# Two transpose places in the front and a last stage entered without a common barrier, in an attention and quantised feed-forward layer

## The edit

The front: `h1t` and `psT` get a second place each (the second `h1t` lies over the buffers for squares, the second `psT` over `psN`; neither of these is in use in the front), tiles below 16 alternate between them, and the copies into `h1fm` of the odd tiles below 16 go to VectorE. ScalarE normalises tile i as soon as tile i - 2 has been turned. The first load of the value weights waits for the second x tile and no longer for the third.

The last stage: the barrier `stage_end` is taken out, and each engine waits only for what it reads or overwrites. The output bias row `obr` gets a place of its own and is loaded during attention; the residual tiles are loaded once the last attention matmul is done. The sum over the last step's exponentials (`accb`) goes to `psS[2]`, issued behind the first quarter of output tile 0. Output tile 1 goes to `psF`, tiles 0 and 2 to 15 to `psY`. The transpose of the first quantised tile stands in output tile 2, behind its third quarter, and no longer behind output tile 1.

```diff
+def h_buf(i):
+    return i % 2 if i < 16 else 0
...
-    sq = [A1(nc.sbuf_tensor("sq%d" % i, [128, 512], BF16)) for i in range(4)]
+    sqs = A1(nc.sbuf_tensor("sqs", [128, 2048], BF16))
+    sq = [sqs[:, k * 512:(k + 1) * 512] for k in range(4)]
...
+    h1t = [st1x.enter_context(nc.sbuf_tensor("h1t", [128, 2048], BF16)), sqs]
...
-    psT = ps1.enter_context(nc.psum_tensor("psT", [128, 2048], BF16))
-    psN = [ps1.enter_context(nc.psum_tensor("psN0", [128, 512], F32)),
-           ps1.enter_context(nc.psum_tensor("psN1", [128, 512], F32))]
+    psT = [ps1.enter_context(nc.psum_tensor("psT0", [128, 2048], BF16)),
+           ps1.enter_context(nc.psum_tensor("psT1", [128, 2048], BF16))]
     ps1.close()
+    ps1n = ExitStack()
+    ps1n.enter_context(nc.psum_tensor("psT_", [128, 2048], BF16))
+    psN = [ps1n.enter_context(nc.psum_tensor("psN0", [128, 512], F32)),
+           ps1n.enter_context(nc.psum_tensor("psN1", [128, 512], F32))]
+    ps1n.close()
...
+    def wait_moved(e, i):
+        if i < 16 and i % 2:
+            e.wait_ge(h1t_dv, i // 2 + 1)
+        else:
+            e.wait_ge(h1t_ev, i // 2 + 1 if i < 16 else i - 7)
...
-        e.wait_ge(stage_end, 3)
+        e.wait_ge(den_ok, NT)
         e.dma_start(bqB[:], bqh.broadcast_to([128, 2048])).then_inc(bq_ld, 16)
         for i in range(1, 16):
             if i % 4 == 0:
                 e.wait_ge(ctx_st[i // 4], 256)
-            if i >= 2:
+            if i == 1:
+                e.wait_ge(pv_mm, NG * NT)
+            else:
                 e.wait_ge(out_mm, 4 * (i - 1))
             load_ctx(i)
...
-        e.wait_ge(x_ld[2], 16)
+        e.wait_ge(x_ld[1], 16)
...
         load_wo(3)
+        e.dma_start(obr[0:128:32, :], obrow_d.rearrange("o (r f) -> (o r) f", r=4)).then_inc(ob_ld, 16)
         e.wait_ge(pv_mm, 4 * NG * 15)
         e.wait_ge(kern_q, 16)
         load_wo(0)
         load_wo(1)
         load_wo(2)
-        e.wait_ge(stage_end, 3)
-        e.dma_start(obr[0:128:32, :], obrow_d.rearrange("o (r f) -> (o r) f", r=4)).then_inc(ob_ld, 16)
+        e.wait_ge(pv_mm, NG * NT)
         for i in range(16):
             if i >= 4:
                 e.wait_ge(out_ok, i - 3)
...
-            if i >= 1:
-                e.wait_ge(h1t_ev, i)
+            b = h_buf(i)
+            if i >= 17:
+                wait_moved(e, i - 1)
+            elif i >= 2:
+                wait_moved(e, i - 2)
             for dc in range(DC):
-                tr = e.transpose(psT[:, dc * 128:(dc + 1) * 128], h1t[:, dc * 128:(dc + 1) * 128], ident[:])
+                tr = e.transpose(psT[b][:, dc * 128:(dc + 1) * 128], h1t[b][:, dc * 128:(dc + 1) * 128], ident[:])
             tr.then_inc(h1t_mm, 1)
...
             values(n - k)
-        e.wait_ge(den_ok, NT)
-        e.matmul(psS[0][:, 0:512], onesm[:], accb[:], start=True, stop=True).then_inc(den_mm, 1)
-        e.drain().then_inc(stage_end, 1)
-        e.wait_ge(stage_end, 3)
+        def turn_quantised(j):
+            e.wait_ge(q_ok, j + 1)
+            if j == 0:
+                e.wait_ge(t_ok, 2)
+            else:
+                e.wait_ge(z_ev, 4 * (j - 1) + 2)
+            for dc in range(DC):
+                tr = e.transpose(psQ[:, dc * 128:(dc + 1) * 128], xq[:, dc * 128:(dc + 1) * 128], ident[:])
+                if dc % 8 == 7:
+                    tr.then_inc(xqt_mm, 1)
         e.wait_ge(ob_ld, 16)
         for i in range(18):
             if i < 16:
                 e.wait_ge(ct_ld[i % 2], 16 * (i // 2 + 1))
-                if i >= 1:
-                    e.wait_ge(t_ok, i)
+                if i == 1:
+                    e.wait_ge(ctx_ev, NT)
+                elif i >= 2:
+                    e.wait_ge(t_ok, 1 if i == 2 else i)
+                ps = psF if i == 1 else psY
                 for fg in range(4):
                     r = 32 * fg
-                    e.matmul(psY[:, fg * 512:(fg + 1) * 512], onesm[r:r + 1, :], obr[r:r + 1, :],
+                    e.matmul(ps[:, fg * 512:(fg + 1) * 512], onesm[r:r + 1, :], obr[r:r + 1, :],
                              start=True, stop=False, tile_position=(r, 0))
                 for fg in range(4):
                     e.wait_ge(wo_ld[fg], 16)
                     for dc in range(DC):
-                        mm = e.matmul(psY[:, fg * 512:(fg + 1) * 512], ctxt[i % 2][:, dc * 128:(dc + 1) * 128],
+                        mm = e.matmul(ps[:, fg * 512:(fg + 1) * 512], ctxt[i % 2][:, dc * 128:(dc + 1) * 128],
                                       wob[fg][:, dc * 512:(dc + 1) * 512], start=False, stop=(dc == DC - 1))
                     mm.then_inc(out_mm, 1)
+                    if i == 0 and fg == 0:
+                        e.wait_ge(den_ok, NT)
+                        e.matmul(psS[2][:, 0:512], onesm[:], accb[:], start=True, stop=True).then_inc(den_mm, 1)
+                    if i == 2 and fg == 2:
+                        turn_quantised(0)
             if i >= 2:
                 j = i - 2
                 e.wait_ge(xqt_ev, 2 * (j + 1))
...
-            if 1 <= i <= 16:
-                e.wait_ge(q_ok, i)
-                if i >= 2:
-                    e.wait_ge(z_ev, 4 * (i - 2) + 2)
-                for dc in range(DC):
-                    tr = e.transpose(psQ[:, dc * 128:(dc + 1) * 128], xq[:, dc * 128:(dc + 1) * 128], ident[:])
-                    if dc % 8 == 7:
-                        tr.then_inc(xqt_mm, 1)
+            if 2 <= i <= 16:
+                turn_quantised(i - 1)
...
-        for t in range(6):
-            layer_norm(t)
+        h1fm_v = h1fm[:].rearrange("p (c t) -> p c t", c=16)
+        def move_h1(i):
+            v.wait_ge(h1t_mm, i + 1)
+            v.tensor_copy(h1fm_v[:, :, i * 128:(i + 1) * 128],
+                          psT[h_buf(i)][:].rearrange("p (c t) -> p c t", c=16)).then_inc(h1t_dv, 1)
+        layer_norm(0)
+        layer_norm(1)
+        layer_norm(2)
+        move_h1(1)
+        layer_norm(3)
+        move_h1(3)
+        layer_norm(4)
+        layer_norm(5)
         v.wait_ge(bv_ld, 16)
         for t in range(16):
             if t == 2:
                 layer_norm(6)
+            if t >= 4 and t % 2 == 0:
+                move_h1(t + 1)
...
         v.wait_ge(den_mm, NT)
-        v.reciprocal(rdB[(NT - 1) % 2][:], psS[0][:, 0:512])
+        v.reciprocal(rdB[(NT - 1) % 2][:], psS[2][:, 0:512])
...
-        v.drain().then_inc(stage_end, 1)
-        v.wait_ge(stage_end, 3)
...
-        v.wait_ge(bq_ld, 16)
...
-                stats(bnO, psY, c)
+                stats(bnO, psF if i == 1 else psY, c)
...
+                if j == 0 and c == 0:
+                    v.wait_ge(bq_ld, 16)
...
-            s.activation(h1fm_v[:, :, i * 128:(i + 1) * 128], psT[:].rearrange("p (c t) -> p c t", c=16),
-                         AF.Copy).then_inc(h1t_ev, 1)
+            s.activation(h1fm_v[:, :, i * 128:(i + 1) * 128],
+                         psT[h_buf(i)][:].rearrange("p (c t) -> p c t", c=16), AF.Copy).then_inc(h1t_ev, 1)
...
-            if i >= 16:
+            if i >= 17:
...
-            if i >= 1:
+            if 2 <= i <= 16:
+                s.wait_ge(h1t_mm, i - 1)
+            elif i >= 17:
                 s.wait_ge(h1t_mm, i)
             if i < 32:
-                s.activation(h1t[:], xs[x_buf(i)], AF.Identity, bias=rs[:, 1:2], scale=rs[:, 0:1]).then_inc(ln1_s, 1)
-            if 1 <= i < 16:
+                s.activation(h1t[h_buf(i)][:], xs[x_buf(i)], AF.Identity, bias=rs[:, 1:2], scale=rs[:, 0:1]).then_inc(ln1_s, 1)
+            if 1 <= i < 17 and i % 2:
                 move_h1(i - 1)
...
-        s.drain().then_inc(stage_end, 1)
-        s.wait_ge(stage_end, 3)
...
-                s.activation(xc[:], psY[:], AF.Identity, bias=nm[:, 0:1], scale=rstd2[:, 0:1]).then_inc(t_ok, 1)
+                s.activation(xc[:], (psF if i == 1 else psY)[:], AF.Identity, bias=nm[:, 0:1], scale=rstd2[:, 0:1]).then_inc(t_ok, 1)
```

More of the change, by code:

```diff
@@ L96, in pair @@
         return [sem(name + "0"), sem(name + "1")]
-    stage_end = sem("stage_end")
     bias_ld, fb_ld = sem("bias_ld"), sem("fb_ld")
@@ L106, in build_program @@
     ln1_v, ln1_s, ident_ok = sem("ln1_v"), sem("ln1_s"), sem("ident_ok")
-    h1t_mm, h1t_ev = sem("h1t_mm"), sem("h1t_ev")
+    h1t_mm, h1t_ev, h1t_dv = sem("h1t_mm"), sem("h1t_ev"), sem("h1t_dv")
     w_ld = pair("w_ld")
@@ L169, in build_program @@
            st1x.enter_context(nc.sbuf_tensor("xst1", [128, 2048], F32))]
-    h1t = st1x.enter_context(nc.sbuf_tensor("h1t", [128, 2048], BF16))
+    h1t = [st1x.enter_context(nc.sbuf_tensor("h1t", [128, 2048], BF16)), sqs]
     st1x.close()
@@ L211, in build_program @@
     ctxt0 = A3(nc.sbuf_tensor("ctxt0", [128, 2048], BF16))
+    obr = A3(nc.sbuf_tensor("obr", [128, 512], BF16))
     Kh.append(A3(nc.sbuf_tensor("Kh1", [128, 4096], BF16)))
@@ L229, in build_program @@
     wob = [A4(nc.sbuf_tensor("wob%d" % i, [128, 8192], BF16)) for i in range(3)] + [wob3]
-    A4(nc.sbuf_tensor("kept", [128, 16 * 2048 + 8192 + 2048], BF16))
```

(10 more changed lines are left out.)

## The program it belongs to

```python
# x: (4, 4096, 2048) f32; H = 16 heads of 128
def _L0_attn_ref(h, Wqkv_w, Wqkv_b, out_w, out_b):
    qkv = (h @ Wqkv_w.T + Wqkv_b).reshape(b, s, 3, H, HD)
    q, k, v = qkv[:, :, 0], qkv[:, :, 1], qkv[:, :, 2]
    attn = softmax(einsum('bthd,bshd->bhts', q, k) / sqrt(HD))
    ctx = einsum('bhts,bshd->bthd', attn, v).reshape(b, s, d)
    return ctx @ out_w.T + out_b

def _L0_ffn_ref(x, kernel, bias):      # fake_quant: 8 bits, round to a scale of amax / 127
    bq = fake_quant(bias, 8, -1); xq = fake_quant(x, 8, -1); kq = fake_quant(kernel, 8, 0)
    return fake_quant(relu(einsum('bsd,df->bsf', xq, kq) + bq), 8, -1)

x = x + layernorm(_L0_attn_ref(layernorm(x), ...))
x = x + layernorm(_L0_ffn_ref(layernorm(x), ...))
```

## The kernel as it stood

| what | value |
|---|---|
| time, median of 3 runs | 2900.01 us (2899.95 to 2902.55) |
| time of the profiled execution | 2901.07 us |
| its span, on the slowest core (core 7) | 2899.1 us |
| spans of the eight cores | 2882.0 to 2899.1 us |
| TensorE matmul busy (PE) | 2794.2 us, 96% |
| VectorE busy (DVE) | 1658.5 us, 57% |
| ScalarE busy (ACT) | 1350.7 us, 47% |
| share of TensorE in the chain that ended last | 92% |
| TensorE busy in the first of 40 equal slices of the span (72.5 us each) | 4 tenths |
| TensorE busy in slices 33 and 34, where the last stage begins | 6 and 8 tenths |

### Its profile

How to read it: one execution, slowest core, us unless ns; L and a number is a source line. 1 busy time by engine, 2 the same in 40 slices (tenths; PEclk the granted TensorE clock), 3 DMA queues, 4 the chain that set the end, 5 groups by cost and what they waited for, 6 DMA issues and landing times.

```text
span 2899.1 us, 41331 instructions; the slowest of 8 cores (2882.0 to 2899.1 us)
## 1 busy us (share of the span) xinstructions
PE 2794.2 (96%) x14589; PEld 1218.5 (42%) x14589; DVE 1658.5 (57%) x2243; ACT 1350.7 (47%) x1369; POOL 57.0 (2%) x106
## 2 busy tenths in 40 slices
PE   4999999999999999999999999999999968999996
PEld 2444444444444444444444444444444423444442
DVE  4545534444432122267777777777766544888887
ACT  4623300000000000288888888888888852444443
POOL 0100000000010000000000000000000000000000
PEclk9999999999999999999999999999999988999998
DMA  7564432323212212333433333433333452223231
GB/s 205 165 154 144 130 100 82 102 82 102 81 54 69 68 39 75 81 75 86 77 80 84 78 81 84 80 72 86 82 62 59 70 90 58 57 61 86 60 80 58
DMA packets 205223, 249.48 MB, mean 86 GB/s; under 512 B 119052, under 2 KB 174464, under 8 KB 192096
## 3 DMA queue, kind: packets, MB, share of 16 engines
q1 hardware_dynamic: 182744, 199.47, 25.7%
q0 software_dynamic: 17856, 44.74, 9.6%
q10 hardware_dynamic: 4424, 2.64, 0.3%
HBM read 221.88 MB, written 67.39 MB: 100 GB/s over the span
## 4 chain that ended last, share of the span: by engine, by line
PE 92%; DMA 3%; ACT 1%; DVE 1%; DVEq 1%; issue 1%; SPq 0%; ACTq 0%; POOLq 0%
PE psF L497 22%; PE psS L582 17%; PE psO L572 15%; PE psF L490 14%; PE psY L650 8%; PE psF L660 7%; PE psS L592 7%; DMA xst<-x 1%; DMA rdB<-rdh 1%; PE psT L481 1%; DMA rdh<-rdT 1%; ACT h1fm L980 1%; PE psN L508 1%; DMA wvb<-x 0%; DVE bn L687 0%
## 5 line engine op out<-in xcount | busy, mean ns | idle before, releaser
L1035 ACT ACTIVATE P<-psS 128x1024 bf16<-128x1024 f32 x1024 | 992.8, 1022 | 467.3 <-PE psS L582 458.8
L497 PE MATMUL psF<-h1fm,wfc 128*128 128x512 bf16 x3072 | 671.3, 379 | 1.9 <-ACT h1fm L980 1.9
L840 DVE TENSOR_TENSOR acc<-acc,P 128x2048 bf16<-128x2048 bf16 x384 | 470.5, 1225 | 189.3 <-ACT P L1035 171.1
L572 PE MATMUL psO<-P,Vh 128*128 128x512 bf16 x2048 | 527.0, 380 | 8.0 <-DVE rdT L819 7.1
L582 PE MATMUL psS<-Qh,Kh 128*128 128x512 bf16 x2048 | 532.7, 383 | 0.0
L497 PEld LDWEIGHTS psF<-h1fm,wfc 128*128 128x128 bf16 x3072 | 296.8, 98 | 363.8 <-issue 12.4
L490 PE MATMUL psF<-wvb,h1fm 128*128 128x512 bf16 x1984 | 431.5, 380 | 0.0
L710 DVE TENSOR_SCALAR qk<-psF,bqkv_sb 128x512 bf16<-128x512 f32 x192 | 143.8, 750 | 363.5 <-PE psF L497 356.9
L572 PEld LDWEIGHTS psO<-P,Vh 128*128 128x128 bf16 x2048 | 200.5, 98 | 251.5 <-issue 11.4
L490 PEld LDWEIGHTS psF<-wvb,h1fm 128*128 128x128 bf16 x1984 | 193.9, 98 | 232.3 <-issue 2.0
L702 DVE TENSOR_TENSOR vst<-psF,bvB 128x512 bf16<-128x512 f32 x128 | 88.1, 691 | 335.0 <-PE psF L490 303.1
(11 more groups left out here) (117 smaller groups left out, 1410.7 us busy)
## 6 DMA issues: line engine op xcount, KB each, us to landing
xst<-x SPq DMA_DIRECT2D x24, 1024.0 KB, 8.8
wfc<-wqk POOLq DMA_DIRECT2D x32, 512.0 KB, 6.8
ktst<-kernT SPq DMA_DIRECT2D x16, 1024.0 KB, 8.8
khh<-qk SPq DMA_DIRECT2D x128, 128.0 KB, 1.8
kst<-kern SPq DMA_DIRECT2D x16, 1024.0 KB, 10.5
out<-zt SPq DMA_DIRECT2D x16, 1024.0 KB, 5.4
rdB<-rdh SPq DMA_DIRECT2D x63, 256.0 KB, 5.9
Kh<-khh SPq DMA_DIRECT2D x15, 1024.0 KB, 9.5
```

Source lines behind the costliest of these rows:

```text
L497: mm = e.matmul(psB[n % 4], wfc[fc % 2][:, dc * 128:(dc + 1) * 128], h1fm[:, dc * 4096 + tt * 512:dc * 4096 + (tt + 1) * 512], start=(dc = ...
L572: mm = e.matmul(psO[t % 2][:], Vh[h % 2][:, kc * 128:(kc + 1) * 128], P[g // 2][:, g % 2 * 1024 + j * 512:g % 2 * 1024 + (j + 1) * 512], s ...
L840: v.tensor_add(acc[:], acc[:], P[m][:]).then_inc(acc_ok, 1)
L1035: s.activation(P[g // 2][:, g % 2 * 1024:(g % 2 + 1) * 1024], psS[n % 3][:], AF.Exp, scale=SMS).then_inc(p_exp, 1)
```

## A guess before measuring

The prediction took TensorE to bound the kernel nearly everywhere, so only its idle time at the two places touched could return: 13 + 16 = 29 us, giving 2871 us, between 2858 and 2884.

## Timing with the edit

New time over old: 0.9938, so faster.

The ratio of the change to the kernel before is 0.9938, with a 95% interval from 0.9914 to 0.9962: 2882 us against 2900.0 us (0.9938 x 2900.01), a gain of 18 us, with 25 us and 11 us at the ends of the interval. The four executions behind the ratio took 2875.45, 2875.63, 2885.49 and 2899.34 us; before, they took 2899.84 to 2902.55 us. The third was set by one core alone (2883.5 us, no other over 2871.3 us), the last by two cores at a granted clock of 0.980; of neither was a trace kept.

A forecast was written before the change was run, and what follows sets the result against it.

The forecast's parts named there:

- Front: First projections and turns: about 25 us of TensorE's idle time waiting for copies, half of it counted as gain, 13 us.
- Last stage: Entry and first output tiles: 7 to 11 us from the early bias row, plus fewer eviction waits; 16 us.
- Keeps it: Stages after the gains: later work is bound by TensorE and keeps the whole 29 us.

The follow-up runs named there:

- the last two runs: The front alone, then the whole change, each with VectorE's wait for rdB later in an attention step: 2875.89 us; then 2864.44, 2865.22 and 2866.61 us.

## Afterwards

### Why the forecast had the right direction and too large a size

The forecast was 2871 us, 29 us under the kernel before: 13 us in the front and 16 us at the entry to the last stage, kept to the end. The measured ratio gives 2882 us, 18 us less than before; the two quickest executions took 2875.5 us, 24.5 us less. The places and the sizes of the two gains were right (30.8 us together in the mean of the cores), and the step that failed was the last one: that later work, bound by TensorE, would keep them. The query/key matmuls took 1.6 us back and attention 3.4 us, so that 25.7 us reached the last quantised matmul.

The rest of the way down to 18 us is two of the four executions behind the ratio, 2885.49 and 2899.34 us. No trace of them was kept, and the kernel before also had executions of 2919.50 and 2931.44 us, beside the last two runs, so that what they lost, and whether the change has a part in it, stays open.

- **Front: 13 us forecast, 15.0 us measured at the first query/key matmul** (120.5 us before, 105.5 us after, mean of the cores). The main part is the order on ScalarE, as argued: before, tile 3's copy stood behind the normalisation of tile 4 and TensorE waited 9.2 us for it. With the two places kept and all copies put back on ScalarE, a wait of 9.1 us returned and the first query/key matmul moved 8.4 us back, to 113.9 us; the other 6.6 us are the two places and the earlier weights. That only about half of the idle time would go, since the data arrive at the same pace, held too: on core 1 the waits for copies fell from 26.1 us to about 5 us, but those for the normalised tiles rose from 15.4 to 22.5 us. VectorE had more room than I gave it: its copy took 1.22 us where I had counted some 2 us and ScalarE takes 1.87 us. The Trainium skill, "VectorE: DVE Perf Modes", section "Why PSUM operands drop a tier", says that an operand in PSUM allows an operation at most the doubled rate, and the single one for 32-bit data. The trace agrees: VectorE's copy of 2,048 16-bit elements out of PSUM took 1.22 us, and its copy of 512 32-bit elements out of PSUM (the context, `raw`) 0.69 us, more than twice as long per element.
- **Last stage: 16 us forecast, 15.8 us measured** (9.0 us at the entry, from the last context matmul to the first output matmul, and 6.8 us from there to the first quantised matmul). The reason was right too: the wait was that for the bias row fetched behind the meeting of the engines. With the meeting kept and only the row loaded during attention, the entry fell from 16.2 to 7.5 us, nearly as short as in the changed kernel (7.2 us), so taking out the meeting itself gained 0.3 us there. Behind it, the second PSUM half for tile 1 replaced two waits of TensorE for an eviction (4.63 and 3.73 us on core 7) by shorter ones for a context load and for the quantised tile (2.97 and 1.48 us on core 1): 8.4 us of waits became 3.8 us in the mean of the cores. For the other 2.2 of the 6.8 us the forecast had no term, so that its 16 us came out partly by luck: outside these waits the stretch took 46.7 us and no longer 48.9 us, at a granted clock of 0.94 and no longer 0.89. How much is the half and how much the earlier loads was not tried apart.
- **"Keeps it": wrong, by 5 us in the mean and by 8.6 us in attention on the core that ended last.** Attention is bound by TensorE, but TensorE hangs on VectorE, and VectorE, in order, waited near the start of each step for a row of inverse sums that goes out to memory and comes back (rdB). Where rdB landed late enough, VectorE fell behind and TensorE waited for it. That happened in two places, and it is the main cause of the loss in the stages behind the front.
- **In the last two of attention's 64 steps it happened on every core.** While 6 MB of output weights were loaded, an rdB load took 9.9 to 19.7 us, where 4.3 us is the median on a core of the changed kernel whose neighbour was not in step with it. These two steps took 46.1 to 51.1 us on the cores of the changed kernel, and 36.8 us where TensorE hardly waited, with VectorE's wait moved. Of the 3.4 us that attention took back, 2.5 us lie here: before, two of the eight cores had paid less than 4 us of waiting and lower clock in these steps, now all pay 9 us or more. That it is the weights that hold rdB up is read from the traces; loading them at another time was not tried.
- **On cores in step with their neighbour it happened in earlier steps too.** When two neighbouring cores began attention within 2.5 us of each other, their loads landed late (6.4 us and not 4.3 us for rdB, 9.9 us and not 6.9 us for 1 MB of keys, in one execution of the changed kernel). In the traces of five kernels (the one before, the changed one, each half of the change alone, and the changed one with all copies on ScalarE), the five pairs within 2.5 us waited 50 to 148 us per core for rdB, the fifteen pairs 3.8 us or more apart 18 to 47 us; attention took 1168.8 us in the median of the former cores and 1162.8 us in that of the latter. Up to the last two steps this cost the pair in step in the changed kernel 1.3 and 3.6 us, the three pairs of the front alone 1.7 to 8.2 us, and the pair in step in the kernel before next to nothing.
- **The front shows the loss most clearly.** Put alone into the kernel before, it brought the first query/key matmul forward by 14.2 us and the last quantised matmul by only 2.6 us, at 2899.24 us; three of its four pairs were in step and attention took 1169.0 us in the mean. With nothing else changed but the place of VectorE's wait for rdB, from near the start to behind the middle of a step, the front alone took 2875.89 us on another chip, with attention at 1154.5 us. Of these 14.6 us, 11.9 us lie in the last two steps, on all cores, and 2.7 us before them. Pairs in step still had late loads (10.2 us for 1 MB of keys on one core) but took 1154.1 to 1157.6 us for attention, where the others took 1152.7 to 1154.9 us. The whole change with the wait moved in the same way took 2864.44 to 2866.61 us, below the 2871 us forecast. So the wait for rdB, placed where it was, is what attention lost by; the comparison of the two kernels with the front alone rests on one execution of each.
- **What the pairs in step crowd is not shown.** Their loads land late at a mean of only 79 GB/s per core. The Trainium skill, "HBM Reference", section "Specifications (TRN2)", says that the two cores of a pair share the bandwidth of their memory. The pairs in step agree with a shared resource; which one was crowded, memory or something in front of it, no run here shows.
- **Open:** whether the front brings neighbours into step or chance did. The start of the query/key matmuls varied over 6.3 us between cores before and over 1.9 us with the front alone, where three pairs were in step; but the changed kernel, with the same front, varied over 5.7 us and had one pair in step, as the kernel before had, and with the wait moved it varied over 2.3 us and had none. No run set the distance of two cores on purpose. Why cores 2 and 3 paid little in the last two steps of attention before the change, and as much as the others after it, is open too. The 1.6 us that the query/key matmuls took longer are not explained either.

### What to carry to other kernels

That a long stage is bound by the bottleneck does not mean that it keeps what was gained ahead of it: look at the waits of the engines that feed the bottleneck, core by core and stretch by stretch, before counting the gain to the end. Put a wait for a round trip through memory as late in an in-order engine's step as the data allow; moving this one by about half a step took the whole change from 2875.5 us, its two quickest executions, to 2865 us, on a chip where the kernel before was no quicker (2901.84 us at best). And before a meeting of engines is taken out, look at which wait ends last there: here it was one small load issued behind the meeting, and moving that load alone gave 8.7 of the 9.0 us that the entry gained.

### What the runs showed of the hardware that was not expected

Where two neighbouring cores ran the same program within 2.5 us of each other, loads landed late at a mean traffic of 79 GB/s per core: 1 MB of keys took 9.9 us to land on one of them, against 6.9 us on a core whose neighbour was 6.6 us away; the distance was read from the traces and not set. Beside three loads of 2 MB in the other queue, a load of 256 KB took 9.9 to 19.7 us to land, on all 40 cores of the five kernels with the early wait. And the copy of a transposed tile from PSUM into strided places took VectorE 1.22 us and ScalarE 1.87 us, so that it is cheaper on the engine to which it was new.
